# An embedding tower on one core: ten tables staged in one buffer, an earlier first gram, and four tables picked in the first round

### What does this kernel compute?

```python
e  = jnp.stack([tbl_f[ids[:, f]] for f in 26 tables], axis=1)      # (2048, 26, 128)
sd = jnp.einsum('bfd,bd->bf', e, dense)                            # with the dense vector
ss = jnp.einsum('bfd,bgd->bfg', e, e)                              # all pairs
z  = concat([dense, sd, ss[:, iu, ju]], axis=1)                    # iu, ju: upper triangle
h  = concat([z, dense], axis=1)                                    # (2048, 607)
h  = maximum(h @ W_top1 + b_top1, 0)                               # 607 -> 512
h  = maximum(h @ W_top2 + b_top2, 0)                               # 512 -> 256
y  = h @ W_top3                                                    # 256 -> 1
```

### Which lines change?

All ten tables go through three stages in the third `vecs` buffer, and the buffer `staged` is gone; the space goes to a third ids buffer and to five more row buffers. `EXTRA` is `[6, 1, 1, 1, 1, 0, 0, 0]`: the first round picks four tables and gathers 22 vectors in each tile. The first gram comes after all 32 parts of the first round and none of the next, with 24 picks behind it. On SyncE's list tables 7, 8 and 9 and one more couple of ids go ahead of the weights. VectorE builds two and a half tables of round 1 between the splits of tables 4 to 6, evicts and folds the first gram, and then splits tables 7 to 9. The first couple of round 1 is written into the third `vecs` buffer, so its eviction waits for all splits.

```diff
-EXTRA = [4, 1, 0, 1, 0, 1, 0, 0]
+EXTRA = [6, 1, 1, 1, 1, 0, 0, 0]
-IDS_BUFFERS = 2
+IDS_BUFFERS = 3
-BEHIND_FIRST_GRAM, BEHIND_GRAM = 16, 5
+BEHIND_FIRST_GRAM, BEHIND_GRAM = 24, 5
 def picks_before_gram(t):
     r = t // 2
+    if t == 0:
+        return ROUND_END[0]
...
     if t == 0:
-        return [16, 16, 16, AHEAD, 0, behind]
+        return [16, 8, 8, 0, 0, behind]
...
-ROW_BUFFERS = 19
+ROW_BUFFERS = 24
...
+def first_round(i):
+    return min(r for r in range(ROUNDS_IN_ALL) if i < NP - EXTRA[r])
...
-        staged = sb("staged", [ROWS_PER_PART, PARTS, P])
         early = vecs[2][:, :, :].rearrange("p b v -> p (b v)")
-        table = [early[0:ROWS_PER_PART, (i % STAGES) * PARTS_OF[i] * P:(i % STAGES + 1) * PARTS_OF[i] * P].rearrange(
-            "p (c d) -> p c d", d=P) for i in range(SMALL_TABLES)]
-        table += [staged[:, :, :] for i in range(SMALL_TABLES, NP)]
+        stages = [early[0:ROWS_PER_PART, k * PARTS * P:(k + 1) * PARTS * P] for k in range(3)]
+        table = [stages[i % STAGES][:, 0:PARTS_OF[i] * P].rearrange("p (c d) -> p c d", d=P) for i in range(NP)]
...
             def load_table(i):
-                if i >= STAGES and i != SMALL_TABLES:
-                    sp.wait_ge(last_kept, i - STAGES + 1 if i < SMALL_TABLES else i)
+                if i >= STAGES:
+                    sp.wait_ge(last_kept, i - STAGES + 1)
...
             load_table(2)
             load_table(3)
+            load_ids(2)
             load_table(4)
-            load_ids(2)
+            load_ids(3)
             load_table(5)
             load_dense(1)
-            load_ids(3)
             load_table(6)
+            load_ids(4)
+            load_table(7)
+            load_table(8)
+            load_table(9)
...
-            asked = 4
+            asked = 5
             for t in range(TILES):
...
-                if t == 0:
-                    load_table(7)
-                if t == 1:
-                    load_table(8)
-                    load_table(9)
...
             def keep_picked(n):
-                r, _ = COUPLES[n]
+                r, j = COUPLES[n]
                 act.wait_ge(onehot_used, units_through(n))
+                if (r, j) == (1, 0):
+                    act.wait_ge(last_kept, NP)
...
                 keep_turned(0, 3)
+                split_first(6)
                 keep_ended(0, GAP_B, GAP_C)
                 for g in range(4, len(groups_of(0))):
                     keep_turned(0, g)
+                    if g == 4:
+                        split_first(7)
                 keep_ended(0, GAP_D)
                 keep_gram(act, nc.scalar.copy, 0, ACT_QUADRANTS, gram_kept_act)
-                keep_held(0, GAP_B, GAP_C, GAP_D)
+                split_first(8)
+                split_first(9)
                 pack(0)
                 keep_held(0, GAP_E)
-                split_first(6)
                 keep_pairs(0)
...
-                if t == 1:
-                    split_first(7)
...
-                if t == 1:
-                    split_first(8)
...
-                if t == 1:
-                    split_first(9)
...
-            built = 0
-            for i in range(SMALL_TABLES):
-                build(built)
-                build(built + 1)
-                built += 2
+            first_tables = NP - EXTRA[0]
+            for i in range(first_tables):
+                build(2 * i)
+                build(2 * i + 1)
                 split_last(i)
-            dve.wait_ge(last_kept, SMALL_TABLES)
-            nc.vector.memset(vecs[2][:, :, VECS:SLOTS], 0.0).then_inc(zeroed, 1)
-            for u in range(built, built_before_gram(0)):
+            build(2 * first_tables)
+            split_last(4)
+            build(2 * first_tables + 1)
+            build(2 * first_tables + 2)
+            split_last(5)
+            for u in range(2 * first_tables + 3, built_before_gram(0)):
                 build(u)
+            split_last(6)
             keep_blocks(0)
             fold(0)
+            split_last(7)
+            split_last(8)
+            split_last(9)
+            dve.wait_ge(last_kept, NP)
+            nc.vector.memset(vecs[2][:, :, VECS:SLOTS], 0.0).then_inc(zeroed, 1)
...
-                    split_last(6)
-                if t == 2:
-                    split_last(8)
-                    split_last(9)
...
-                    if t == 1 and u == built_before_gram(0) + 3:
-                        split_last(7)
...
-                    if c == 0 and (r == 0 or r == 1 and i >= NP - EXTRA[0]):
+                    if c == 0 and r == first_round(i):
                         pe.wait_ge(last_kept, i + 1)
```

### What did one profiled run look like?

One profiled execution on the slowest core, in us unless ns is written; L12 is line 12 of the kernel. 1 busy time (PEld: TensorE's weight loads), 2 busy tenths in 40 slices (PEclk: granted clock), 3 DMA queues, 4 the chain that ended last, 5 costly groups with the idle time before them and its releaser, 6 DMA issues.

```text
span 412.0 us, 10695 instructions
## 1 busy us (share of the span) xinstructions
PE 356.2 (86%) x4290; PEld 341.7 (83%) x4290; DVE 302.2 (73%) x826; ACT 175.5 (43%) x443; POOL 266.6 (65%) x274
## 2 busy tenths in 40 slices
PE   0767186869899999999899999999999999999867
PEld 0666176868898999999899999998999999898856
DVE  3897357837878979887888968888898879874250
ACT  1352053444354445353534445444445353454551
POOL 5777737767557676777777775767776757667000
PEclk9999778898999999999999999999999999999997
DMA  6999616545434252325443443335242433312000
GB/s 139 236 224 248 136 27 141 127 114 75 95 65 78 77 89 56 84 64 106 78 88 74 88 101 59 84 69 104 71 100 56 103 72 82 81 27 53 15 2 1
DMA packets 25157, 36.97 MB, mean 90 GB/s; under 512 B 6515, under 2 KB 18931, under 8 KB 25108
## 3 DMA queue, kind: packets, MB, share of 16 engines
q1 hardware_dynamic: 16468, 18.58, 23.2%
q0 software_dynamic: 8640, 17.71, 17.4%
HBM read 36.26 MB, written 0.01 MB: 88 GB/s over the span
## 4 chain that ended last, share of the span: by engine, by line
PE 54%; DVE 21%; DMA 9%; issue 7%; SPq 5%; ACT 4%; DVEq 0%
PE picked L657 18%; DVE onehot L562 17%; PE gram L713 11%; PE pre L669 8%; PE small L680 6%; PE turned L694 5%; DMA idb<-in_picked_ids 5%; PE pre L666 3%; DMA vecs<-in_table 3%; DVE blocks L298 2%; ACT blocks L298 1%; PE small L726 1%; SPq L360 1%; DMA staged<-in_table 1%; ACT parts L397 1%
## 5 line engine op out<-in xcount | busy, mean ns | idle before, releaser
L387 POOL DMA_INDIRECT rows<-in_table,idx x270 | 266.3, 986 | 114.8 <-issue 71.3
L657 PE MATMUL picked<-onehot,parts 125*128 125x256 f32 x1268 | 171.6, 292 | 23.8 <-DVE parts L549 17.6
L657 PEld LDWEIGHTS picked<-onehot,parts 125*128 125x128 f32 x1268 | 160.8, 197 | 25.5 <-issue 18.6
L562 DVE TENSOR_SCALAR onehot<-idb,rowid_small 125x256 fp32r<-125x256 int32 x384 | 117.7, 380 | 30.7 <-DMA idb<-in_picked_ids 21.0
L713 PE MATMUL gram<-vecs 128*59 128x54 f32 x2048 | 64.4, 222 | 20.6 <-DVE blocks L298 16.8
L713 PEld LDWEIGHTS gram<-vecs 128*59 128x59 f32 x2048 | 60.5, 137 | 25.0 <-issue 15.2
L562 DVE TENSOR_SCALAR onehot<-idb,rowid_large 125x256 fp32r<-125x256 int32 x250 | 76.5, 380 | 4.2 <-PE picked L657 4.2
L298 ACT COPY blocks<-gram 27x216 f32<-27x216 f32 x160 | 52.7, 329 | 52.7 <-PE gram L713 47.8
L406 ACT COPY vecs<-turned 128x512 f32<-128x512 f32 (+2 forms) x82 | 42.5, 570 | 67.1 <-PE turned L694 67.1
L298 DVE COPY blocks<-gram 27x216 f32<-27x216 f32 x96 | 36.1, 385 | 29.1 <-PE gram L713 27.0
L669 PE MATMUL pre<-pairs,w1p 117*128 117x128 f32 x360 | 50.0, 275 | 0.0
(11 more groups left out here) (48 smaller groups left out, 126.6 us busy)
## 6 DMA issues: line engine op xcount, KB each, us to landing
idb<-in_picked_ids SPq DMA_DIRECT2D x35, 256.0 KB
rows<-in_table,idx POOLq DMA_INDIRECT x270
vecs<-in_table SPq DMA_DIRECT2D x6, 448.0 KB
staged<-in_table SPq DMA_DIRECT2D x4, 560.0 KB
dense_rows<-in_dense SPq DMA_DIRECT2D x16, 64.0 KB
w1p<-in_w_pairs SPq DMA_DIRECT2D x1, 702.0 KB
late<-in_w_dense SPq DMA_DIRECT2D x1, 512.0 KB, 11.4
w2s<-in_w SPq DMA_DIRECT2D x1, 512.0 KB
```

Of the source, the lines that this page charges most:

```text
L387: pool.indirect_dma_start(rows[:, n % ROW_BUFFERS, :], None, tables[f], bass.IndirectOffsetOnAxis(ap=idx[:, t, f:f + 1], axis=0),).then_in ...
L562: last = nc.vector.tensor_scalar(onehot[u % UNIT_BUFFERS][:, c, :], idb[n % IDS_BUFFERS][0:ROWS_PER_PART, i % 2, :], rowid[i][:, at:at + 1 ...
L657: last = nc.tensor.matmul(dst, parts[i][:, c, a, :], onehot[u % UNIT_BUFFERS][:, c % half, :], start=(c == 0 and a == 0), stop=(c == PARTS ...
```

### How long did it take before?

| | |
|---|---|
| time, median of 3 | 415.45 us (414.87 to 416.08) |
| the profiled execution's own time, and its span | 413.78 us, 412.0 us |
| mean granted TensorE clock | 0.967 |
| TensorE busy | 356.2 us (86%), 4290 matmuls and transposes |
| of it picking | 171.6 us, 1268 matmuls |
| of it turning gathered rows | 38.6 us, 270 transposes |
| VectorE busy | 302.2 us (73%) |
| ScalarE busy | 175.5 us (43%) |
| GpSimd busy | 266.6 us (65%), 270 gathers |

### Did it help?

New time over old: 0.9529, so faster.

| | before | after |
|---|---|---|
| time, median | 415.16 us (4 runs, 414.24 to 416.08) | 395.77 us (4 runs, 395.31 to 401.7) |
| span of the profiled execution | 412.0 us | 393.4 us |
| TensorE busy | 356.2 us | 347.8 us |
| TensorE idle in the span | 55.8 us | 45.6 us |

The ratio is 0.9529, with a 95% interval of 0.9501 to 0.9558: 19.4 us faster by the medians.

What follows compares the result with a forecast made beforehand. The prediction took TensorE as the bound from 110 us on, with waits ahead of that. From 415.5 us it took 6 us of TensorE work and 4 us of waits: 405.5 us, range 398 to 413.

Steps and rivals of the forecast that it cites:

- TensorE is the bound from 110 us on, not ahead of it: From 110 us TensorE is busy in all but a few per cent; ahead, about 73 us work, about 37 us idle.
- The ids behind the weights are what the first gram waited for: At the first gram's eviction: VectorE waits 10.47 us for ids issued behind the weights, 9.5 us of TensorE's waits.
- Of the 22 us that TensorE waits up to 110 us, the wait for the very first table aside, 4 us net are won: Up to 110 us, after the first table's wait: 4 us net credited of 22 us of TensorE waits.
- Tables 7 to 9 no longer come late: Ahead of 110 us: tables 7 to 9 no longer come late; no size of its own.
- 52 picking matmuls less, six transposes more, 6 us net, most of it on the path: Picks and gathers: 52 matmuls fewer, 7.0 us; six transposes back, 0.9 us; net 6 us of TensorE work, mostly on the path.
- TensorE starves for one-hots until about 50 us, and perhaps again for the sixth couple's ids: After the change: TensorE waits for one-hots until about 50 us, perhaps again for ids now behind the weights; no size.
- The other side: Table 7's split lands late ahead of first gram's eviction, ids stall VectorE: two 10 us waits, 418 us; slower 0.11.

### Why was the prediction too cautious?

The main cause: the kernel before lost TensorE time in its first 110 us at two places where an engine stood in program order behind a transfer that came late. One was a couple of ids (the ids of two tables for one round), queued behind the weights, that held up VectorE for 8.26 us ahead of the first gram's eviction. The other was table 9, which came through the one staging buffer and held up ScalarE, and through it TensorE, at 91.6 us. Moving those ids ahead of the weights, with nothing else changed, took the time to 0.9757 of that of the kernel before; moving the split of table 9 alone took it to 0.9896; both together took it to 0.9589, where the whole change reaches 0.9529. (Layer 1 of a tile, below, is the first matmuls of its tower; its start marks how far TensorE has come.)

- *TensorE is the bound from 110 us on, not ahead of it.* Right in kind. The prediction added up 73 us of work and 37 us of pauses ahead of 110 us; the stretches give 69 and 41 us. About three quarters of the gain in idle time, 7.5 of 10.2 us, came from there.
- *The ids behind the weights are what the first gram waited for.* Right, and shown by the move of the ids alone: 8.26 us of VectorE's wait gone, and layer 1 of the first tile 8.2 us earlier. The 10.47 us that the prediction gives as VectorE's wait is the transfer's time from issue to landing; VectorE waited for 8.26 us of it.
- *Of the 22 us that TensorE waits up to 110 us, the wait for the very first table aside, 4 us net are won.* This is the step that failed. TensorE's idle time fell from 55.8 to 45.6 us, 10.2 us, and where a wait went the matmuls behind it also ran faster. The prediction took it that the waits would largely come back as waits for one-hots. In the kernel after those were 1.1 us, and with the ids moved alone layer 1 of the first tile came earlier by nearly the whole of the wait: the wait didn't come back.
- *Tables 7 to 9 no longer come late.* Named, but not priced; this belongs to the same step. Of the three parts of the launch that the starts of layer 1 of the first two tiles divide, the middle one gained the most, from 28.7 to 21.3 us with the same matmuls, against 5.2 us ahead of it and 6.0 us behind. With the split of table 9 moved alone it took 23.1 us, and the whole launch 3.9 us less. The sign stood in TensorE's waits, 3.8 us put down to "issue" ahead of layer 2, and in ScalarE's 3.8 us for the staged table. The rest of the middle part's gain was 2.1 us of busy time, as matmuls behind the pause had run at a granted clock of 0.54, and 1.4 us of a wait for the eviction of the second tile's gram, which the move of table 9 alone left standing (2.03 us).
- *52 picking matmuls less, six transposes more, 6 us net, most of it on the path.* The counts were right (1268 to 1216, 270 to 276), the place was not. Picking six tables in the first round of the kernel after, as before, brings back 32 of the 52 matmuls, 3.7 us net by the prediction's prices; it cost nothing that could be measured (394.44 us, 0.9517). TensorE idles there anyway, and layer 1 of the first tile started only 1.2 us later. Gathering in the later rounds as before brings back the other 20, 2.4 us net; the time was 399.09 us (0.9616), and 2.9 us came back where they were reckoned, behind layer 1 of the second tile. So of the 6 us only the part in the later rounds was on the path. TensorE's busy time fell by 8.4 us in all, but at least 3.3 us of that is clock and not work: 2.1 us in the middle part, where eight layer-2 matmuls that took 3.61 us before take 1.89 us after, and 1.2 us at the end of the launch, where the same 35 matmuls met a granted clock of 0.84 after and 0.71 before. No run shows that the change brought this last piece: the same end met 0.84 with six tables picked in the first round, and 0.71 with the later rounds as before.
- *TensorE starves for one-hots until about 50 us, and perhaps again for the sixth couple's ids.* The time came out by luck: the picks behind the first gram stopped at 49.4 us and went on at 53.4 us, but between two matmuls with no wait in the program, and not for one-hots. The second half didn't happen; those ids were issued at 52.5 us and no build waited for them.
- *The other side: the split of table 7 lands late, ahead of the first gram, and the next ids stall VectorE.* The first half did happen, at a third of the size. ScalarE waited 3.31 us for table 7, and the gram stood behind it; the stall of VectorE didn't come. ScalarE's list in the kernel after:

```profile
37.93 0.63 ACT L409 COPY vecs<-turned 128x512 f32<-128x512 f32 x1
41.87 1.26 ACT L400 CAST parts<-vecs 125x1280 fp32r<-125x1280 f32 x1 [3.31 <-DMA vecs<-in_table]
43.03 0.47 ACT L409 COPY vecs<-turned 128x384 f32<-128x384 f32 x1
```

TensorE's list at the same place, with the wait for the last gathered rows and then the pause behind table 7:

```profile
39.23 0.90 PE L699 MATMUL turned<-ident,rows 128*128 128x128 f32 x3 [2.81 <-DMA rows<-in_table,idx]
43.60 4.05 PE L718 MATMUL gram<-vecs 128*59 128x54 f32 x96 [3.47 <-issue]
```

So the change's own staging had a price: layer 1 of the first tile starts at 75.9 us, where the move of the ids alone reached it at 72.9 us. In front of it stand 9.1 us of waits for gathered rows, 3.5 us behind table 7 and the pause of 4.0 us from 49.4 us; how the 3.0 us divide among them no run shows. The Trainium skill, "DMA: Bandwidth & Descriptors", section "Issuing engines are not separate DMA queues", says that transfers issued from SyncE and GpSimd share the same 16 engines. The trace agrees: at a DMA share of 1.06, while SyncE loaded tables 7 to 9, the last gather of the first tile took 9.00 us from its issue to its landing; one issued at 78.24 us, at a share of 0.21, took 2.5 us.

### What carries over to other kernels?

Where a stretch is bound by waits, find each wait's last transfer and look at what was queued ahead of it and which engine stands behind it in program order. One couple of ids moved in the order of loads won half of what a rebuilt staging won (2.4% of 4.7%). Work taken out of a stretch where the bound engine idles won nothing that could be measured; price each term in the stretch where it acts. Price a pause with what follows it: with the split of table 9 moved, the stretch lost 3.4 us of idle time and, with the same matmuls, 2.2 us of busy time, as no matmul in it ran at the lower clock any more. And before a difference of one or two us is put down to an edit, compare parts of the launch that both kernels have in common: 1.25 us of one such difference were clock alone.

### What did the runs show of the hardware?

- In the kernel after TensorE's granted clock was 0.93 from 25 to 30 us, a stretch of which it idled 4.34 us, and then 0.50, the 1.2 GHz level, from 30 to 45 us, although it was busy for 4.53 us of the 5 us from 30 to 35.
- The same 35 matmuls at the end of the launch took 6.86 us of busy time at a mean granted clock of 0.84 (the kernel after) and 8.10 us at 0.71 (the kernel before), with nothing in them changed.
- While the DMA engines were full, the issue of a small transfer on SyncE took up to 5.82 us (the second layer's bias, 128 KB, in the kernel after; 5.11 us before), where that of a 560 KB table took 0.31 us. Everything behind it in SyncE's list waits as long.
- In the kernel after TensorE paused for 3.96 us after the first two picking matmuls of a one-hot buffer, from 49.4 to 53.4 us, between two matmuls with no wait between them in the program; with the later rounds as before the pause was 2.21 us, from 49.75 us, at the same two matmuls. DMA was full at the time. The traces show one candidate: the DMA queue that the profile calls q8, "instruction", moves 34 packets of 16 KB in a launch. In the other six kernels its first packet starts between 36.8 and 40.3 us; in these two it starts at 49.9 and 49.3 us, as TensorE stops. That TensorE waited for instructions is not shown: no run tests it.
